# Two-layer graph attention: in the second layer a head's softmax sums turned by two DMAs instead of TensorE transposes, and the order of a head's end regrouped

## The edit

A head's sums no longer go through TensorE. ScalarE still copies b_den to b_den_s; SyncE then stores one partition of each of the four column groups (4 x 512 values) to memory, into the first eight rows of the buffer of the mask, which is on chip by then, waits for it, and loads them back as 128 partitions x 16 values, one value a piece. VectorE waits for that load in place of ScalarE's copy. The two groups that are left both run behind tile 3 of the next head, and VectorE's two finishing steps move from tiles 6 and 10 (12) to 9 and 13 (15).

```diff
--- before.py
+++ after.py
@@ -873,7 +873,7 @@
     TK = IW // P
     G_TR, G_PJ = KT * NT // 4, NT
     G_PREP = G_TR + G_PJ + 2
-    G_END = 3
+    G_END = 2
     X_IN = 4
     M_IN = 4
     MEAN, ROWS = G_PREP - 2, G_PREP - 1
@@ -884,7 +884,7 @@
     behind = {t: [] for t in range(TB)}
     for n in range(NH):
         for k in range(G_END):
-            behind[n * NT + 1 + k].append(("end", n - 1, k))
+            behind[n * NT + 3].append(("end", n - 1, k))
     for i in range(G_TR // 2):
         behind[29 + i] += [("prep", 2 * i), ("prep", 2 * i + 1)]
     for i in range(G_PJ // 2):
@@ -982,7 +982,7 @@
         p_ready = sem("b_p_ready")
         p_used = sem("b_p_used")
         den_copied = sem("b_den_copied")
-        sums_taken = sem("b_sums_taken")
+        den_in, den_out = sem("b_den_in"), sem("b_den_out")
         num_copied = sem("b_num_copied")
         end_ready = sem("b_end_ready")
         end_free = sem("b_end_free")
@@ -1046,6 +1046,21 @@
                     row = s_dram[hd * NT:(hd + 1) * NT, :].rearrange("(a t) p -> a (t p)", a=1)
                     sp.dma_start(r[:, hd, :], row.broadcast_to([P, N])).then_inc(s_in[hd], 16)
 
+            def turn_den(b, n):
+
+                sp.wait_ge(den_copied, b * NH + n + 1)
+                sp.sem_inc(waited, 1)
+                m = b * NH + n
+                if m == 0:
+                    for k in range(M_IN):
+                        sp.wait_ge(mask_in[k], 16)
+                rows = near[4 * (n % 2):4 * (n % 2) + 4, :].bitcast(F32)
+                sp.dma_start(rows, den_s[0:P:32, n % 2, :]).then_inc(den_out, 16)
+                sp.wait_ge(den_out, 16 * (m + 1))
+                sp.dma_start(sums_s[:].rearrange("p (c k) -> p c k", c=4),
+                             rows.rearrange("c (k p) -> p c k", p=P),
+                             allow_slow_non_contiguous=True).then_inc(den_in, 16)
+
             def load_part(b, n, first):
                 if not (first and n < 2):
                     sp.wait_ge(out_stored[n % 2], 16 * (2 * b + n // 2))
@@ -1062,6 +1077,7 @@
                     sp.wait_ge(p_ready, b * TB)
                     sp.sem_inc(waited, 1)
                     spread_s(b, (3,))
+                    turn_den(b - 1, 3)
                 if nxt:
                     sp.wait_ge(u_ready[3], b + 1)
                     sp.sem_inc(waited, 1)
@@ -1072,10 +1088,13 @@
                 if not first:
                     store_part(b - 1, 3)
                 load_part(b, 1, first)
+                turn_den(b, 0)
                 store_part(b, 0)
                 load_part(b, 2, first)
+                turn_den(b, 1)
                 store_part(b, 1)
                 load_part(b, 3, first)
+                turn_den(b, 2)
                 if nxt:
                     sp.wait_ge(s_in[3], 16 * b + 16)
                     sp.sem_inc(waited, 1)
@@ -1088,6 +1107,7 @@
             rows_out(0)
             spread_s(0, (0, 1, 2, 3))
             batches(sp, batch)
+            turn_den(B - 1, 3)
             store_part(B - 1, 3)
             for k in range(2):
                 sp.wait_ge(out_stored[k], 16 * B * NH // 2)
@@ -1173,14 +1193,6 @@
                 act.wait_ge(p_used, PB + (b * NH + n + 1) * NT)
                 nc.scalar.activation(den_s[:, n % 2, :], den[:, n % 2, :], ACT.Copy).then_inc(den_copied, 1)
 
-            def take_sums(b, n, bank, begin=False):
-
-                act.wait_ge(end_ready, (b * NH + n) * G_END + 1)
-                if not begin:
-                    act.wait_ge(y_step, b * NH + n)
-                sums = pj[:, bank, :].rearrange("p (k c z) -> p c k z", k=TK, c=4)[:, :, :, 0]
-                nc.scalar.activation(sums_s[:].rearrange("p (c k) -> p c k", c=4), sums, ACT.Copy).then_inc(sums_taken, 1)
-
             def make_u(b, hd):
 
                 act.wait_ge(gq_ready, b + 1)
@@ -1209,10 +1221,8 @@
                     copy_den(b - 1, 3)
                 make_u(b, 3)
                 if not first:
-                    take_sums(b - 1, 3, at[("end", -1, 0)])
                     exp_neg(b - 1, 3)
                 copy_den(b, 0)
-                take_sums(b, 0, at[("end", 0, 0)], first)
                 if nxt:
                     make_rstd(b + 1)
                 exp_neg(b, 0)
@@ -1222,12 +1232,10 @@
                 if nxt:
                     sum_h(b + 1)
                 copy_den(b, 1)
-                take_sums(b, 1, at[("end", 1, 0)])
                 exp_neg(b, 1)
                 move(G_TR, G_TR + G_PJ)
                 move(MEAN, MEAN + 1)
                 copy_den(b, 2)
-                take_sums(b, 2, at[("end", 2, 0)])
                 if nxt:
                     make_r(b + 1)
                     make_gq(b + 1)
@@ -1253,7 +1261,6 @@
                 make_u(0, hd)
             batches(act, batch)
             copy_den(B - 1, 3)
-            take_sums(B - 1, 3, last_banks()[0])
             exp_neg(B - 1, 3)
 
         @block.vector
@@ -1304,16 +1311,16 @@
             def finish_sums(b, n, banks):
 
                 m = b * NH + n
-                dve.wait_ge(sums_taken, m + 1)
+                dve.wait_ge(den_in, 16 * (m + 1))
                 nc.vector.tensor_tensor(den_c[:], sums_s[:], lone_c[:], ALU.add).then_inc(den_added, 1)
                 dve.wait_ge(den_added, m + 1)
                 nc.vector.reciprocal(rz[:], den_c[:]).then_inc(den_ready, 1)
                 dve.wait_ge(den_ready, m + 1)
                 for half in range(2):
-                    dve.wait_ge(end_ready, m * G_END + 2 + half)
+                    dve.wait_ge(end_ready, m * G_END + 1 + half)
                     scale = rz[:].rearrange("p (c k z) -> p c k z", c=4, z=1)
                     nc.vector.tensor_tensor(y[:, :, half * DH:(half + 1) * DH].rearrange("p (c k) d -> p c k d", c=4),
-                                            pj[:, banks[1 + half], :].rearrange("p (k c d) -> p c k d", k=TK, c=4),
+                                            pj[:, banks[half], :].rearrange("p (k c d) -> p c k d", k=TK, c=4),
                                             scale.broadcast_to([P, 4, TK, DH]), ALU.mult).then_inc(end_free, 1)
                 dve.wait_ge(end_free, 2 * (m + 1))
                 dve.sem_inc(y_step, 1)
@@ -1344,9 +1351,9 @@
                             bb, nn = (b, n - 1) if n else (b - 1, 3)
                             if jt == 3:
                                 take_num(bb, nn)
-                            if jt == 6:
+                            if jt == 9:
                                 finish_sums(bb, nn, [at[("end", n - 1, k)] for k in range(G_END)])
-                            if jt == (12 if n == 1 else 10):
+                            if jt == (15 if n == 1 else 13):
                                 finish_elu(bb, nn)
                         if i == 6:
                             dve.wait_ge(prep_free, (b + 1) * G_PREP)
@@ -1437,11 +1444,8 @@
 
             def finish(b, n, k, bank):
 
-                if k == 0:
-                    pe.wait_ge(den_copied, b * NH + n + 1)
-                else:
-                    pe.wait_ge(num_copied, 2 * (b * NH + n) + k)
-                src = den_s[:, n % 2, :] if k == 0 else num_s[:, n % 2, k - 1, :]
+                pe.wait_ge(num_copied, 2 * (b * NH + n) + k + 1)
+                src = num_s[:, n % 2, k, :]
                 for i in range(TK):
                     last = nc.tensor.transpose(pj[:, bank, i * P:(i + 1) * P], src[:, i * P:(i + 1) * P], ident[:])
                 last.then_inc(end_ready, 1)
@@ -1450,9 +1454,7 @@
 
                 if group[0] == "prep":
                     return prep_free, (b + 1) * G_PREP + group[1] + 1
-                if group[2] == 0:
-                    return sums_taken, b * NH + group[1] + 1
-                return end_free, 2 * (b * NH + group[1]) + group[2]
+                return end_free, 2 * (b * NH + group[1]) + group[2] + 1
 
             def batch(b, first, nxt):
                 groups, at = groups_of(first, nxt), bank_of(first, nxt)
@@ -1520,8 +1522,6 @@
             for k in range(G_END):
                 if k == 0:
                     pe.wait_ge(end_free, 2 * (B * NH - 1))
-                if k == 2:
-                    pe.wait_ge(sums_taken, B * NH)
                 finish(B - 1, 3, k, last_banks()[k])
 
 
```

## The program it belongs to

```python
def _L1_gnn_ref(h, adj, W, a):
    q = (h @ W).reshape(B, N, H, D)                  # B=8, N=2048, H=4, D=64
    e_src = jnp.einsum('bnhd,d->bnh', q, a[:D])
    e_dst = jnp.einsum('bnhd,d->bnh', q, a[D:])
    e = e_src[:, :, None, :] + e_dst[:, None, :, :]
    e = jnp.where(e >= 0, e, 0.2 * e)
    e = jnp.where((adj > 0)[None, :, :, None], e, -9e15)
    attn = jax.nn.softmax(e, axis=2)
    h_prime = jnp.einsum('bijh,bjhd->bihd', attn, q)
    return jax.nn.elu(h_prime.reshape(B, N, H * D))

h = jnp.maximum(_layernorm(x), 0.0)
x = x + _L1_gnn_ref(h, adj, W, a)
```

## Where the time went without the edit

| | |
|---|---|
| measured time, median of 3 | 4259.91 us (4255.98 to 4260.97) |
| the profiled execution | 4256.97 us, span 4255.2 us |
| TensorE (PE) busy | 4077.0 us, 96% |
| VectorE (DVE) busy | 3359.2 us, 79% |
| ScalarE (ACT) busy | 2560.8 us, 60% |
| L1291 b_p, VectorE, x512 | mean 2345 ns, idle before 132.8 us, of it 123.0 for PE b_den L1480 |
| L1476 b_num, TensorE, x8192 | idle before 17.2 us, all for DVE b_p L1291 |
| waits of PE, 3200 to 3650 us | 2.2 us in 4 times, for DVE b_p, longest 0.6 us |
| last b_den of the kernel | begins 4241.64 us and takes 0.90 us; the last b_y multiplies begin at 4244.68 us |
| granted TensorE clock | 0.991 of full speed |

### Its profile

One profiled execution on the slowest core, in us unless ns is written; L12 is line 12 of the kernel. 1 busy time (PEld: TensorE's weight loads), 2 busy tenths in 40 slices (PEclk: granted clock), 3 DMA queues, 4 the chain that ended last, 5 costly groups with the idle time before them and its releaser, 6 DMA issues. The chain is left out here.

```text
span 4255.2 us, 110443 instructions
## 1 busy us (share of the span) xinstructions
PE 4077.0 (96%) x48140; PEld 1510.3 (35%) x48140; DVE 3359.2 (79%) x3642; ACT 2560.8 (60%) x4338; POOL 1946.6 (46%) x1109
## 2 busy tenths in 40 slices
PE   6999999999999999999999995899999999999998
PEld 2334334334334334334334332333333333333332
DVE  7776776776776776776776775689898989989898
ACT  6886886886887887887887886332323232222310
POOL 1787787787787787787787794000000000000000
PEclk9999999999999999999999998899999999999999
DMA  7012022022022022022022022202122121202021
GB/s 282 19 34 59 23 62 59 22 64 59 22 63 59 22 64 59 22 63 59 22 63 59 21 63 83 71 21 86 51 55 68 33 82 30 81 21 81 21 66 25
DMA packets 261506, 235.76 MB, mean 55 GB/s; under 512 B 141856, under 2 KB 230304, under 8 KB 254880
## 3 DMA queue, kind: packets, MB, share of 16 engines
q1 hardware_dynamic: 261024, 228.70, 18.6%
HBM read 140.31 MB, written 38.01 MB: 42 GB/s over the span
## 5 line engine op out<-in xcount | busy, mean ns | idle before, releaser
L326 POOL TENSOR_TENSOR a_both<-a_e 128x1024 f32<-128x1024 f32 x512 | 1222.5, 2388 | 649.6 <-PE a_den L795 482.6
L1291 DVE SCALAR_TENSOR_TENSOR b_p<-b_r,b_q,b_mask 128x2048 f32<-128x2048 f32 x512 | 1184.4, 2345 | 132.8 <-PE b_den L1480 123.0
L405 ACT ACTIVATE a_e<-a_e 128x1024 f32<-128x1024 f32 x1024 | 1056.7, 1055 | 279.2 <-DVE a_e L562 265.2
L562 DVE SCALAR_TENSOR_TENSOR a_e<-a_sc,a_limit 128x1024 f32<-128x1024 f32 x1024 | 1201.5, 1215 | 22.9 <-PE a_sc L726 21.9
L785 PE MATMUL a_num<-a_e,a_v 128*32 128x512 f32 x8192 | 973.1, 593 | 28.3 <-DVE a_part L575 20.9
L1476 PE MATMUL b_num<-b_p,b_u 128*32 128x512 f32 x8192 | 978.1, 595 | 17.2 <-DVE b_p L1291 17.2
L726 PE MATMUL a_sc<-a_q_st,a_kh_st 128*32 128x512 f16 x8192 | 811.4, 380 | 18.7 <-DVE a_e L562 14.0
L726 PE MATMUL a_sc<-a_q_st,a_kl_st 128*32 128x512 f16 x8192 | 809.9, 379 | 0.0
L1107 POOL PARTITION_ALL_REDUCE b_top<-b_dmax x8 | 3.0, 372 | 1377.4 <-DVE b_dmax L1280 1325.8
L575 DVE TENSOR_TENSOR a_part<-a_num,a_part 128x512 f32<-128x512 f32 x448 | 308.9, 690 | 400.9 <-ACT a_part L429 399.2
L429 ACT ACTIVATE a_part<-a_den 64x512 f32<-64x512 f32 x1024 | 605.6, 591 | 25.3 <-POOL a_ctxT L334 5.1
(11 more groups left out here) (134 smaller groups left out, 2884.1 us busy)
## 6 DMA issues: line engine op xcount, KB each, us to landing
b_r<-s_rows SPq DMA_DIRECT2D x32, 1024.0 KB, 6.5
a_kh_st<-a_k_hi SPq DMA_DIRECT2D x128, 128.0 KB, 2.3
a_kl_st<-a_k_lo SPq DMA_DIRECT2D x128, 128.0 KB, 2.3
a_h<-x SPq DMA_DIRECT2D x8, 2048.0 KB, 9.1
a_o<-x SPq DMA_DIRECT2D x8, 2048.0 KB, 8.4
b_hv<-x SPq DMA_DIRECT2D x32, 512.0 KB, 5.8
b_xr<-x SPq DMA_DIRECT2D x32, 512.0 KB, 4.2
out<-b_xr SPq DMA_DIRECT2D x32, 512.0 KB, 3.8
```

What stands on the lines that cost most here:

```text
L326: nc.gpsimd.tensor_tensor(both[:, ch % 2, :, :], e[:, s, :, :], e[:, s + 1, :, :], ALU.add).then_inc(both_ready, 1)
L405: nc.scalar.activation(tile, tile, ACT.Exp, scale=float(D) ** -0.5).then_inc(p_ready, 1)
L562: nc.vector.scalar_tensor_tensor(e[:, slot(at), :, :], sc[:, 2 * (jt % 2):2 * (jt % 2) + 2, :], -EDGE, spread(limit[:, jt % NT, ib * IW:(i ...
L1291: nc.vector.scalar_tensor_tensor(p[:, jt % PB, :], r[:, n, :], q[:, n, jt:jt + 1], mask[:, jt, :], ALU.max, ALU.mult).then_inc(p_ready, 1)
```

## Forecast, written ahead of the run

TensorE was taken to set the pace in the second layer. Terms -22.6 + 26 + 8 + 7 + 5 = +23 us, a little taken off the third and fourth, gave 4281 us, range 4268 to 4298; slower 88%.

## Measured

New time over old: 1.0054, so slower.

The changed kernel takes 4280.74 us (median, 4279.32 to 4282.66) against 4259.18 us in the same series: a ratio of 1.0054, 95% interval 1.0041 to 1.0066, so it is slower by 0.54%. The profiled executions' spans are 4277.5 and 4255.2 us, 22.3 us apart; that difference is what the traces are asked to account for.

What follows compares the result with a forecast made beforehand.

Steps and rivals of the forecast that it cites:

- wait behind tile 37: Next batch's projection waits for head 1's first-half bank, freed behind VectorE's tile 41: 3.7 us, 7 batches, +26 us.
- wait behind tile 54: Turn of r waits the same way for tile 57, less one tile: 1.1 us, 7 times, +8 us.
- statistics stretch: At a batch's start the later finish falls into VectorE's statistics work: about 1 us a batch, +7 us.
- behind the last head: After the last head the DMAs stand on the path in place of the turn: about +5 us.
- A removed group is worth 0.73 us: One turning group per head goes from TensorE's stream, 31 inside it, 0.73 us each: 22.6 us less.
- The DMAs stay hidden: Store 1.8 us, load 4.1 us, about 7 us after a head's end with the copy; VectorE asks some 17 after.
- the ring through the banks: Behind tile 37, TensorE needs a bank freed behind VectorE's tile 41, which needs TensorE's tile 37 used: 3.7 us a batch.

## Afterwards

### Why the prediction was right, and which of its terms were not

**Main cause.** VectorE's finish of a head empties the two PSUM banks that later groups of TensorE need. At tile 9 of the next head instead of tile 6 it comes behind a weight tile (p) that cannot be begun before TensorE has used an earlier one, as there are only four buffers; so TensorE waits for an engine that waits for it. That costs 3.6 us behind tile 37 of a batch's 64, where the projections for the next batch need a bank, and 1.1 us behind tile 54, where the rows of r are turned, in each of 7 batches: 32.8 us of waiting, and about 13 us more follow the long stops, against 31.3 us saved at the heads' ends. Moving only VectorE's finish, in the kernel before, made it 43.0 us slower, with the same 25.2 and 7.6 us of waits as in the changed kernel. Putting only the finish back, in the changed kernel, removed both waits and gave 4238.0 us where the changed kernel had taken 4280.7, and 0.46% less than the kernel before (ratio 0.9954, 0.9939 to 0.9969). The turn of the sums by DMA and the one slot that the two other groups share are together a gain; the moved finish turns it into a loss.

**Step by step.** The forecast was 4281 us; 4280.74 were measured, against 4259.18 for the kernel before (ratio 1.0054, 1.0041 to 1.0066). The terms, against the two traces:

| term | forecast, us | measured, us |
|---|---|---|
| 31 heads' ends, without the transposes of the sums and with the other two groups behind one tile | -22.6 | -31.3 (1.01 each) |
| wait behind tile 37, 7 times | +26 | +25.2 |
| what follows that wait, the lower clock above all | none | +13.2 |
| wait behind tile 54, 7 times, and what follows it | +8 | +7.9 (7.6 are the wait) |
| statistics stretch (tiles 22 to 30 of a batch) | +7 | +3.5 |
| behind the last head | +5 | +3.6 |
| start of the layer and first batch | none | +0.3 |
| sum | +23 | +22.4 (spans: +22.3) |

The measured terms are differences of the start times of the same tiles of both kernels. In the statistics stretch VectorE, beside its p tiles, finishes the statistics that normalise the next batch.

- *A removed group is worth 0.73 us.* Mis-sized. A group is four transposes of 128 x 128. The 0.73 us is what one group with a tile to itself costs, and that the other two groups now share a tile was not priced. In the kernel before, three groups behind three tiles cost 3 x 0.73 = 2.17 us (unrounded); two behind one cost 1.16; the difference is 1.01 us. The kernel before with just the two numerator groups behind one tile shows the unpriced part alone: 0.29 us a head, and 5.6 us less in time. The Trainium skill, TensorEngine Tiling (Array Packing), Key Properties, says that changing the tiling mode drains TensorE. The weighing runs on 32 columns and the transposes on 128, so a shared slot saves one such change each way; the 0.29 us is in line with that, though no run here separates the drain from other costs of the change.
- *The DMAs stay hidden.* Right. The load of the 2,048 single values lands after 2.9 us (forecast by the nearest row: 4.1), and VectorE waits for it only at the very end, 3.8 us. There the store and the load lengthen the path by 3.6 us; forecast were 5.
- *TensorE stops for 3.7 us behind tile 37 and for 1.1 us behind tile 54, in 7 batches.* Right, in place, number and length (3.57 to 3.72 and 1.09).
- *What a stop costs beyond its length.* Missed. The sum had the length of the stop alone. Behind each of the seven long stops the granted clock went to about half for some 3 us, and the projections took 3.1 to 3.8 us instead of 1.96. In the third batch the clock stayed down longer (0.50 over the 4 us from 3210.2 us), and there 3.1 us were lost beyond the stop; elsewhere it was 1.5 to 1.9. From the start of tile 37 to that of tile 39 the seven batches lost 38.4 us, of which 25.2 are the wait and 13.2 us follow it. With the finish one tile earlier (tile 8) the stop is 1.0 us, the clock stays at 1.00, the projections take 1.99 us and only 0.2 us a time follow the wait. So, as an estimate, about 7 x 0.2 = 1.4 of the 13.2 us come with a stop of any length seen here, and about 11.8 with the clock. The two levels are those that the Trainium skill gives in TensorE: Matmul & The Clock Gate, What's actually happening (half and full, nothing between), and the 0.50 of the trace is the lower one.
- *The later finish crowds the statistics stretch, +7.* Too large, and for the wrong reason. TensorE's waits for p tiles rose from 6.6 to 10.1 us; but with the finish back at tile 6 they rose further, to 14.1 us. And the late finish alone, in the kernel before, made the stretch 2.5 us shorter. The rise is thus not from the later finish. By this stretch TensorE has saved about 2 us in a batch at two heads' ends, VectorE sets the pace in it, and part of the saving ends as waiting: with the finish at tile 6, 1.25 us of the 2.0 in each of six batches. The kernel before with the two numerator groups behind one tile, which saves 0.58 us by then, waits 0.53 us longer. With the finish at tile 9 the stretch is 0.6 us longer than before, which is 1.0 us more than with the late finish alone (0.4 us shorter in each of six batches). Why the late finish by itself shortens the stretch was not tried.

So that the total came within 1 us is luck. The saving was put 8.7 us too small and the 13.2 us behind the long stops were not counted; the 4.5 us that are left between these two are taken up by the statistics stretch, put 3.5 us too high, and the end, put 1.4 too high. The direction rests on the ring through the banks, which was foreseen and is shown.

### What to carry to other kernels

Before a consumer step is moved later in a static order, look for every later producer group that takes its bank, and ask whether the work put ahead of the step itself needs that producer's last tile; if so, the move can stop the producer until that work and the step are done. Here the stop was 3.6 us: a weight tile of 2.35 us and the steps up to the multiply that empties the bank. Having the step one tile earlier (8 instead of 9) took it to 1.0 us, and three tiles earlier removed it. Judge changes that are made together one by one: here the turn by DMA and the shared slot, with the finish in its old place, gain 0.46%, and with the finish moved the kernel loses 0.54%.

### What the runs showed of the hardware that was not expected

- A stop of TensorE of 3.6 us in an otherwise dense stream was followed by about half clock in 14 of 14 cases (7 in the changed kernel, 7 in the kernel before with the late finish; the projections behind it took 3.1 to 3.8 us instead of 1.96), and 1.5 to 3.1 us beyond the stop were lost each time. Behind stops of 1.0 and 1.1 us, 21 cases, the granted clock did not fall and at most 0.2 us were lost. In the changed kernel with the finish back at tile 6, waits of up to 1.9 us for a p tile left the granted clock at 1.00 too.
- Four 128 x 128 float32 transposes between column-tiled matmuls cost 0.73 us, eight of them 1.16 us. From these two, an estimate: 0.30 us come with going over and back and 0.43 us with each four.
- A load of 2,048 single 4-byte values from memory landed in 2.9 us (median; 2.7 to 4.8 over all 32), less than the 4.1 us of a load with 2,048 pieces of 256 bytes.
